# Pairwise products of 32 fields as 32x32 blocks in quarters of the array, and what is taken from them, in a DLRM tower kernel

## The diff under test

**Products.** `product` multiplies each 32x32 block on the diagonal alone: per tile 8 matmuls of 32 columns (2 halves of the depth, 4 blocks), each in its quarter of the array's columns and of PSUM's lanes, in place of 2 of 128 columns. The results need a quarter of the room in gram_ps; the rest of one bank holds the numbers for `mark` (spread_ps), which Vector reads in PSUM, and ids_bc and its copy are gone.

**Order.** The planner takes all four pairs of a unit in one step (the last four pairs are taken in twos), books 2 + 4 passes a pair for them, and never does so in two steps running. HOT_FROM is 2 in place of 3. The first unit's products are no longer put between the hot ones, one pair a step, but stand in step 5. The very last transposes are split: the last row but one, then products of pair 62, then the last row and the last two tiles.

**Slots.** `take` on Vector alone: one copy of the lower 16 of all lanes and one masked copy of the upper 16 straight from PSUM, in place of two copies on each of two engines and a masked copy. z cells: 7 on Vector, 9 on Scalar. The unit before the last: 7 cells on Pool, 9 on Scalar.

**Start.** Six transposes of the identity on Tensor before the first pair (WARM_EARLY). Vector puts together hot_number for the first hot batch (16 copies) and does the other 16, the rest of row_number and two memsets after the copy of pair 8. Sync loads table 0 when the first rows have landed, and the mask after the second transposes.

```diff
+WARM_EARLY = 6
...
-HOT_FROM = 3
+HOT_FROM = 2
...
+TURNED, PAIR_COST = 2, 4
+
+
+def group(i):
+
+    many = UNIT // 2 if i < GRAM_PAIRS - UNIT // 2 else 2
+    return list(range(i, min(i // many * many + many, GRAM_PAIRS)))
...
+def gram_passes(due):
+    return TURNED + PAIR_COST * len(due) if due else 0
...
-    due = []
-    for i in range(at, min(at + 2, GRAM_PAIRS)):
-        if not can_multiply(i, step) or 4 + 8 * (len(due) + 1) + layer_passes(step) > SHARE:
-            break
-        due.append(i)
+    due = group(at)
+    if (not all(can_multiply(i, step) for i in due) or 4 + gram_passes(due) + layer_passes(step) > SHARE
+            or any(len(g) > 2 for g in GRAMS[-1:])):
+        due = []
...
-    many = max(0, SHARE - 4 - 8 * len(due) - layer_passes(step)) // HOT_PASSES if step >= HOT_FROM else 0
+    many = max(0, SHARE - 4 - gram_passes(due) - layer_passes(step)) // HOT_PASSES if step >= HOT_FROM else 0
...
-DVE_CELLS, ACT_CELLS = CELLS[:9], CELLS[9:]
+DVE_CELLS, ACT_CELLS = CELLS[:7], CELLS[7:]
...
-        gram_ps = [psum(f"gram_ps{i}", [P, UNIT, J, F]) for i in range(2)]
+        gram_ps = [psum(f"gram_ps{i}", [P, 2 * UNIT, F]) for i in range(2)]
...
+        spread_ps = psum("spread_ps", [P, J, HF, HOT_TILES])
...
-            sp.wait_ge(transposed, 1)
+            sp.wait_ge(rows_landed[0], 16)
+            load_table(0)
+            sp.wait_ge(transposed, 2)
             sp.dma_start(upper_sb[:], takes_upper).then_inc(upper_loaded, 16)
-            load_table(0)
...
-            spread(pool, nc.gpsimd.tensor_copy, CELLS, z_pool, LAST_UNIT - 1)
+            spread(pool, nc.gpsimd.tensor_copy, DVE_CELLS, z_pool, LAST_UNIT - 1)
...
+            def take(u, tiles, products, pairs, part):
+
+                dve.wait_ge(gram_ready, pairs)
+                if u >= 2:
+
+                    dve.wait_ge(z_dve, u - 1)
+                    dve.wait_ge(z_act, u - 1)
+                nc.vector.tensor_copy(slots[:, u % 2, tiles, :], products[:, :, 0:S]).then_inc(lower_ready, 1)
                 dve.wait_ge(upper_loaded, 16)
-                dve.wait_ge(taken, times)
-                nc.vector.copy_predicated(slots[:, u % 2, tiles, 0:S], upper_sb[:, tiles, :],
-                                          slots[:, u % 2, tiles, S:F]).then_inc(slots_ready, 1)
+                dve.wait_ge(lower_ready, part)
+                nc.vector.copy_predicated(slots[:, u % 2, tiles, :], upper_sb[:, tiles, :],
+                                          products[:, :, S:F]).then_inc(slots_ready, 1)
...
-            for h in range(len(HOT)):
+            def number_hot(h):
+
                 dve.wait_ge(turned, h + 1)
                 for a in range(A):
                     for j in range(J):
                         done = nc.vector.tensor_copy(hot_number[F * a:F * a + F, h, j, :],
                                                      row_number_t[F * j:F * j + F, h, a:HOT_FIELD:A])
                 done.then_inc(hot_numbered, 1)
-            number(slice(UNIT * (FIRST + 1), TILES))
-            nc.vector.memset(ctx_sb[:], 0.0)
-            nc.vector.memset(w1c_sb[:], 0.0).then_inc(ctx_cleared, 1)
+
+            number_hot(0)
...
-                    numbers = ids_bc[:, :, f, BT * h:BT * (h + 1)]
+                    numbers = spread_ps[:, :, f, BT * h:BT * (h + 1)]
...
+                if p == UNIT:
+
+                    for h in range(1, len(HOT)):
+                        number_hot(h)
+                    number(slice(UNIT * (FIRST + 1), TILES))
+                    nc.vector.memset(ctx_sb[:], 0.0)
+                    nc.vector.memset(w1c_sb[:], 0.0).then_inc(ctx_cleared, 1)
...
-            take_blocks(dve, nc.vector.tensor_copy, (0, 1), LAST_UNIT, FIRST_SIX, GRAM_PAIRS - 1, blocks_ready)
-            take_upper(LAST_UNIT, FIRST_SIX, blocks_ready, 2 * UNITS)
-            take_blocks(dve, nc.vector.tensor_copy, (0, 1), LAST_UNIT, LAST_TWO, GRAM_PAIRS, last_blocks_ready)
-            take_upper(LAST_UNIT, LAST_TWO, last_blocks_ready, 2)
+            take(LAST_UNIT, FIRST_SIX, gram_ps[LAST_UNIT % 2][:, FIRST_SIX], GRAM_PAIRS - 1, UNITS)
+            take(LAST_UNIT, LAST_TWO, last_products, GRAM_PAIRS, UNITS + 1)
...
-            act.wait_ge(ids_spread, 1)
-            nc.scalar.copy(ids_bc[:].rearrange("p j f t -> p (j f t)"), spread_ps).then_inc(ids_bc_ready, 1)
...
-                for u in ENDED[p]:
-                    take_blocks(act, nc.scalar.copy, (2, 3), u, ALL, UNIT // 2 * (u + 1), blocks_ready)
 
                 for u in ENDED[p - 1] if p else []:
-                    if u < LAST_UNIT - 1:
-                        spread(act, nc.scalar.copy, ACT_CELLS, z_act, u)
+                    spread(act, nc.scalar.copy, ACT_CELLS, z_act, u)
...
-                    done = nc.tensor.matmul(product_ps(t), x, x, start=(k == 0), stop=(k == KD - 1))
+
+                    for j in range(J):
+                        own = x[:, F * j:F * j + F]
+                        done = nc.tensor.matmul(product_ps(t)[F * j:F * j + F, :], own, own,
+                                                start=(k == 0), stop=(k == KD - 1))
...
-                    pe.wait_ge(blocks_ready, 2 * (u - 1))
+                    pe.wait_ge(slots_ready, u - 1)
...
+            for _ in range(WARM_EARLY):
+                nc.tensor.transpose(hot_ps[:, 1, 0:N], identity[:], identity[:])
...
+            pe.wait_ge(xt_ready[1], LAST_PAIR // 2)
+            transpose(2 * LAST_PAIR).then_inc(transposed, 1)
+
             for i in range(sum(map(len, GRAMS[:LAST_PAIR])), GRAM_PAIRS - 1):
                 gram(i)
+
+            pe.wait_ge(hot_copied, HF)
+            transpose(2 * LAST_PAIR + 1).then_inc(transposed, 1)
             last_gram()
```

More of the change, by code:

```diff
@@ L186, in dlrm_tower @@
         hot_ids_apart = sbuf("hot_ids_apart", [P, J, HF, HOT_TILES])
-        ids_bc = sbuf("ids_bc", [P, J, HF, HOT_TILES])
         ones = sbuf("ones", [P, P])
@@ L194, in dlrm_tower @@
         xt = sbuf("xt", [P, XT_RING, 2, KD, P])
-        slots = sbuf("slots", [P, 2, UNIT, F])
+        slots = sbuf("slots", [P, 2, UNIT, S])
         z = sbuf("z", [P, MM, B])
@@ L337, in spread @@
             for j, q in cells:
-                held = slots[F * j:F * j + F, u % 2, :, 0:S].rearrange("p g (m q) -> p m g q", q=Q)
+                held = slots[F * j:F * j + F, u % 2].rearrange("p g (m q) -> p m g q", q=Q)
                 if b in HOT:
@@ L401, in copy_last @@
             copy(xt[:, LAST_PLACE % XT_RING, i], tile_ps(2 * LAST_PAIR + i)).then_inc(last_xt_ready[i], 1)
-        def take_blocks(engine, copy, quadrants, u, tiles, pairs, done):
-            engine.wait_ge(gram_ready, pairs)
-            if u >= 2:
-                engine.wait_ge(z_dve, u - 1)
-                engine.wait_ge(z_act, u - 1)
-            for j in quadrants:
-                held = gram_ps[u % 2][F * j:F * j + F, tiles, j, :]
-                if pairs == GRAM_PAIRS:
-                    held = xt_ps[0][F * j:F * j + F, 1].rearrange("p g (j f) -> p g j f", j=J)[:, :, j, :]
-                last = copy(slots[F * j:F * j + F, u % 2, tiles, :], held)
-            last.then_inc(done, 1)
         ALL, FIRST_SIX, LAST_TWO = slice(0, UNIT), slice(0, UNIT - 2), slice(UNIT - 2, UNIT)
@@ L438, in unit @@
             def unit(u):
-                take_blocks(dve, nc.vector.tensor_copy, (0, 1), u, ALL, UNIT // 2 * (u + 1), blocks_ready)
-                take_upper(u, ALL, blocks_ready, 2 * (u + 1))
+                take(u, ALL, gram_ps[u % 2][:, ALL], UNIT // 2 * (u + 1), u + 1)
                 if u < LAST_UNIT - 1:
@@ L553, in _ @@
             copy_last(act, nc.scalar.copy, 0)
-            act.wait_ge(slots_ready, LAST_UNIT)
-            take_blocks(act, nc.scalar.copy, (2, 3), LAST_UNIT, FIRST_SIX, GRAM_PAIRS - 1, blocks_ready)
-            take_blocks(act, nc.scalar.copy, (2, 3), LAST_UNIT, LAST_TWO, GRAM_PAIRS, last_blocks_ready)
             spread(act, nc.scalar.copy, LAST_CELLS[1], z_act, LAST_UNIT)
@@ L613, in spread_ids @@
                 pe.wait_ge(ids_apart, 2)
-                numbers = hot_ids_apart[:].rearrange("p j f t -> p (j f t)")
-                for half in range(2):
-                    done = nc.tensor.matmul(spread_ps[:, half * B:(half + 1) * B], ones[:], numbers[:, half * B:(half + 1) * B],
-                                            start=True, stop=True)
+                for half in (slice(0, J // 2), slice(J // 2, J)):
+                    done = nc.tensor.matmul(spread_ps[:, half].rearrange("p j f t -> p (j f t)"), ones[:],
+                                            hot_ids_apart[:, half].rearrange("p j f t -> p (j f t)"), start=True, stop=True)
                 done.then_inc(ids_spread, 1)
@@ L659, in z_complete @@
                 pe.wait_ge(w1_loaded, 16)
-                units = max(map(ORDER.index, range(BT // UNIT * batch, BT // UNIT * (batch + 1)))) + 1 - (batch == LAST)
-                pe.wait_ge(z_dve, units)
```

(4 more changed lines are left out.)

24 lines of the change are left out of this document (6 added, 18 removed).

## The computation

```python
e = jnp.stack([tbl_0[ids[:, 0]], ..., tbl_31[ids[:, 31]]], axis=1)   # 512 x 32 x 256
dots = jnp.einsum('bnd,bmd->bnm', e, e)
z = dots[:, iu, ju]                                   # iu < ju: 496 a sample
h = jnp.concatenate([z, dense_ctx], axis=1)           # 512 x 512
h = jnp.maximum(h @ W_top1 + b_top1, 0.0)             # W_top1 512 x 512
h = jnp.maximum(h @ W_top2 + b_top2, 0.0)             # W_top2 512 x 256
y = h @ W_top3                                        # W_top3 256 x 1
```

## Baseline

| | us |
|---|---|
| median of 3 runs | 175.37 |
| lowest, highest | 175.30, 175.48 |
| profiled execution, its own time | 174.69 |
| its span, first to last instruction | 172.8 |

### One profiled run, no edit

One profiled execution on the slowest core, in us unless ns is written; L12 is line 12 of the kernel. 1 busy time (PEld: TensorE's weight loads), 2 busy tenths in 40 slices (PEclk: granted clock), 3 DMA queues, 4 the chain that ended last, 5 costly groups with the idle time before them and its releaser, 6 DMA issues.

```text
span 172.8 us, 3163 instructions
## 1 busy us (share of the span) xinstructions
PE 152.4 (88%) x1146; PEld 139.8 (81%) x1146; DVE 96.6 (56%) x278; ACT 72.0 (42%) x190; POOL 121.4 (70%) x144
## 2 busy tenths in 40 slices
PE   0484989999999899999996999999699996995894
PEld 0233878888888799989995999999599995985892
DVE  3999228358222249899456557671928446442702
ACT  2030116424231617777545455471726535430520
POOL 3778777777777777777777777777777777774700
PEclk9998799999999999999999999999999999999999
DMA  1386948696973333434333333434343333331000
GB/s 30 91 250 185 292 138 274 174 330 188 354 210 110 97 118 91 122 96 113 103 106 106 103 113 97 118 95 118 95 115 101 103 112 104 111 96 56 6 0 0
DMA packets 11744, 22.13 MB, mean 128 GB/s; under 512 B 2582, under 2 KB 7728, under 8 KB 11601
## 3 DMA queue, kind: packets, MB, share of 16 engines
q0 software_dynamic: 5760, 15.74, 31.3%
q1 hardware_dynamic: 5969, 6.19, 11.4%
HBM read 21.92 MB, written 0.00 MB: 127 GB/s over the span
## 4 chain that ended last, share of the span: by engine, by line
PE 68%; POOL 9%; DMA 8%; DVE 5%; issue 5%; ACT 3%; SPq 0%; ACTq 0%; DVEq 0%; POOLq 0%
PE gram_ps L593 25%; PE xt_ps L567 11%; PE mlp_ps L605 9%; POOL rows L353 9%; PE hot_ps L605 7%; PE mlp_ps L669 7%; DMA rows<-in_table,hot_number 6%; PE mlp_ps L677 4%; ACT h_sb L526 2%; DVE hot_number L470 2%; PE mlp_ps L655 2%; DMA rows<-in_table,row_number 2%; DMA identity<-in_eye 1%; PE gram_ps L669 1%; DVE z L345 1%
## 5 line engine op out<-in xcount | busy, mean ns | idle before, releaser
L353 POOL DMA_INDIRECT rows<-in_table,row_number x64 | 60.7, 949 | 21.4 <-issue 18.0
L353 POOL DMA_INDIRECT rows<-in_table,hot_number x56 | 55.9, 999 | 17.1 <-issue 15.5
L567 PE MATMUL xt_ps<-identity,rows 128*128 128x128 f32 x238 | 39.2, 284 | 11.8 <-DMA rows<-in_table,row_number 10.8
L567 PEld LDWEIGHTS xt_ps<-identity,rows 128*128 128x128 f32 x238 | 28.8, 145 | 17.8 <-issue 9.2
L593 PE MATMUL gram_ps<-xt 128*128 128x128 f32 x248 | 32.7, 282 | 0.0
L593 PE MATMUL gram_ps<-hot_xt 128*128 128x128 f32 x256 | 31.6, 275 | 0.4 <-ACT hot_xt L532 0.4
L345 DVE COPY z<-slots 32x32 f32<-32x32 f32 x133 | 29.8, 224 | 2.1
L593 PEld LDWEIGHTS gram_ps<-xt 128*128 128x128 f32 x248 | 30.8, 199 | 0.0
L593 PEld LDWEIGHTS gram_ps<-hot_xt 128*128 128x128 f32 x256 | 30.0, 192 | 0.6 <-issue 0.6
L387 DVE COPY hot_xt<-xt_ps 128x512 f32<-128x512 f32 x14 | 14.7, 1047 | 24.3 <-PE xt_ps L567 24.1
L345 ACT COPY z<-slots 32x32 f32<-32x32 f32 x104 | 25.6, 246 | 4.3 <-DVE slots L424 3.1
(11 more groups left out here) (55 smaller groups left out, 94.7 us busy)
## 6 DMA issues: line engine op xcount, KB each, us to landing
hot_table<-in_table SPq DMA_DIRECT2D x3, 896.0 KB
hot_table<-in_table SPq DMA_DIRECT2D x1, 1152.0 KB
rows<-in_table,row_number POOLq DMA_INDIRECT x64, 2.8
w1z_sb<-in_w1z SPq DMA_DIRECT2D x1, 1024.0 KB, 5.2
rows<-in_table,hot_number POOLq DMA_INDIRECT x56, 2.8
w_sb<-in_w SPq DMA_DIRECT2D x1, 512.0 KB, 5.9
hot_table<-in_table SPq DMA_DIRECT2D x3, 104.0 KB
hot_table<-in_table SPq DMA_DIRECT2D x1, 98.0 KB
```

The source lines that it names most:

```text
L353: nc.gpsimd.indirect_dma_start(rows[:, n % RING, :], None, table, bass.IndirectOffsetOnAxis(ap=numbers, axis=0),).then_inc(rows_landed[n % ...
L567: done = nc.tensor.transpose(tile_ps(n)[:, k, :], rows[:, n % RING, k * P:(k + 1) * P], identity[:])
```

## A guess before measuring

Pool's 120 gathers, 1.25 us apart, plus an uncovered tail were taken as the bound. Gather stretches -2.9, landing +0.4 and tail -1.9 sum to -4.4, from 175.37 to 171.0 us; range 170.0 to 174.4.

## On the chip

| | before | after |
|---|---|---|
| median of 20 runs, us | 175.43 | 174.77 |
| lowest, highest | 174.06, 177.11 | 171.04, 177.22 |
| profiled execution, its own time | 174.69 | 174.53 |
| its span | 172.8 | 172.7 |
| last gather starts | 155.08 | 154.58 |

The account below looks back on a forecast made before the run.

Parts of the forecast that it names:

- Part 1: Pool's long gathers under one_hot's marking: reading numbers from PSUM removes their stretches, -2.9 us (bounds 0 and -2.9).
- rival (a): Pool's gathers keep their stretches because reading the indices is slow, not the port; 173.5 us, chance 0.10.
- Part 2: Whether Tensor can follow the faster Pool: no stall from the ring, +0.4 us for landing (bounds 0 and 2.0).
- U: Tensor's time for one unit of 64 matmuls, 128 passes of 32 columns; taken as 2.0 us.
- (b): Tensor's quarters go one after another, U = 4.0, Pool stands up to 2.0; 172.9 us, up to 174.5, chance 0.12.
- (c): A 32-column pass on Tensor can't hide its own load, U = 10.4; about 268 us, chance 0.11.
- Tensor idles a third of the time and Pool sets the pace: Later steps: Tensor's path would bring the last row pair at 122 us, Pool's at 155.4.
- +0.4 for the ring: Pool's gathers wait for transposes four pairs back; stall 0, +0.4 us added for rows landing under table loads.
- The 29 us less of product time bring 0 by themselves: Tensor's shorter products save no time, since Pool sets the pace.
- Other edits: Start, slots and z cells: Vector and Scalar aren't waited for at Pool's pace; 0 us.
- Part 3: Tail, from the last row's transposes (L) to the first layer: 6.06 becomes 4.1 us; -1.9 taken (bounds -1.4, -2.2).
- Rival (d): Tensor's clock falls at the end, so the first layer starts 2.3 us later; 173.3 us, chance 0.05.

Follow-up runs that it names:

- experiment 4: The changed kernel with the planner taking two pairs of tiles a step instead of four; 172.50 us, ratio to before 0.9855.
- experiment 1: The kernel before with only the marking of one_hot reading the numbers in PSUM, their copy to SBUF gone; 172.63 us, ratio 0.9858.
- experiment 8: The kernel before with numbers read in PSUM and the change's end, products still 128x128; 170.98 us, ratio to before 0.9709.
- experiment 2: The changed kernel with the numbers copied to SBUF by Scalar and read there again; 177.84 us, ratio to before 0.9995.
- experiment 6: The changed kernel with whole units, each batch's first layer one step later and third layer two steps behind relu2; 172.57 us, ratio 0.9787.
- experiment 7: experiment 4 plus 12 idle transposes in each of the last ten steps without products or layers, 6 before the last row; 170.92 us, ratio 0.9721.
- experiment 9: experiment 6 with the idle transposes of experiment 7 added near the end; 174.12 us, ratio to before 0.9948.
- experiment 5: The changed kernel with 256 unused 32x32 products (512 passes) on Tensor ahead of the first transposes; one execution, 182.83 us.

## Looking back

### Why the prediction was right, and where it wasn't

**The bound.** Right: Pool sets the time wherever Tensor keeps up, with 120 gathers 1.25 us apart. In experiment 4 Pool isn't stopped once, and in experiments 1 and 8, with Tensor 88% and 89% busy, the ring stops it for some 0.7 and 1.0 us in all.

**Part 1, -2.9.** Right. Its last gather would have started at 151.9 without later stops, 155.08 - 2.9 = 152.2 was forecast. The bound of 0, and rival (a) with it, are out by experiments 1 and 2.

**Part 2, the size of U.** Right for a unit by itself. Timeline of Tensor in after:

```profile
23.06 1.87 PE L592 MATMUL gram_ps<-xt 128*32 128x32 f32 x128
24.87 0.66 PE L571 MATMUL xt_ps<-identity,rows 128*128 128x128 f32 x4
```

128 passes from 23.06 to 24.87 are 1.8 us, 14 ns each, where 2.0 was taken; (b)'s and (c)'s mechanisms are out. But a unit in which a packet ends can take longer, 3.2 us from 64.72 to 67.90 and 4.2 from 55.31 to 59.48, and the last is above the 4 us that the prediction named as a sign of being wrong. The rule cited there, a floor of about 25 ns between matmuls from the Trainium skill ("TensorE: Matmul & The Clock Gate", § Wait — 56ns, not 53.3ns?), does not hold for four quarters in turn.

**Part 2, "Tensor idles a third of the time and Pool sets the pace", and +0.4 for the ring.** This step failed. I added Tensor's work (122 us of path; the 54.4 us from which that sum starts comes from no row, and a few us either way would not have changed the comparison) and compared it with Pool's 155.4, as if idle time could always be spent on catching up. Tensor works in order, and its path has waits that no sum of passes shows: 15.2 us at the first and third layers, since a unit now comes at once and its 3 us of slots and z stand on Vector and Scalar ahead of what the layers need; 8.8 us of gaps where a packet of 256 instructions is used up; and 36.7 us of span (six windows) at the granted clock of 0.50, where eight passes of transposes take 1.97 us in place of 1.09. Together they make Tensor late by all of the ring's slack: with the first of the three cut to 5.8 us Pool's stops fall to 0.9 us (experiment 6), with the first two nearly gone there are none (experiment 4). What it cost: the last gather starts at 154.58 in place of 152.6 (2.7 us of stops where I had put 0.4, less 0.3 gained elsewhere), 2.0 us; and the last row's transposes are 5.25 us behind it in place of the 2.85 that I had kept from before, since Tensor is still late, 2.4 us. That is the 4.4. "The 29 us less of product time bring 0 by themselves" was still kind: experiment 2 has all of it and stands at 0.9995, experiment 8 has none of it and is as fast as any. (By the prediction's own numbers it would be 16 units x (3.6 - 2.0) = 25.6 us, not 29; nothing hangs on it.)

**Other edits, nothing.** Nothing stands against it for the start, where Pool is first held at 60.86; wrong for "Vector and Scalar are not waited for at Pool's pace": they are, for 15.2 us, by Tensor.

**Part 3, -1.9.** Right: L + 4.11 in place of L + 6.06, and the last 8.8 us stayed. Between experiments 1 and 8 the end is worth 1.7 us by the medians, or 2.6 by the ratios (0.9858 and 0.9709).

**Rival (d).** Its mechanism is there, but not where I put it. I weighed the clock for the last 5 us and called them dense; it fell six times, first at 59.5, and the sixth time beyond 150 us, which the prediction had named as a sign of being wrong (this window of after, in the order us, busy us of each engine, clock, DMA share, GB/s):

```profile
151.70:158.40 6.70, 5.81 (x148) 4.51 (x152) 2.17 (x7) 1.61 (x6) 2.92 (x4) 0.50 0.30 87
```

It was back at 1.00 when the last row's transposes began, so in after the tail itself didn't pay. Where it does, in experiment 4, filling gains 1.6 to 2.4 us in all and 1.45 in the stretch for which I gave 2.3.

**The number.** That 172.9 lies in the range is not the mechanism's merit: Part 1 and Part 3 came out as forecast, Part 2 did not, and the range reached up to 174.4 for the sake of (b), slow quarters, which is not what happened.

**What stays open.** How the 1.9 us between 171.0 and the 172.9 of the ratio, or the 3.8 to after's median, divide between the layers' waits, the instructions and the clock isn't shown; they may well make each other worse. Moving the layers gives 1.2 to 2.2; no kernel was made with the gaps for instructions alone removed. Nor was the new split of slots and z cells (slots on Vector alone, nine z cells on Scalar in place of seven) tried by itself. Why a stretch with 9.33 us busy in 13.50 had the clock at 0.50 throughout, as this window of after shows, was not taken apart either:

```profile
124.40:137.90 13.50, 9.33 (x159) 7.86 (x160) 4.39 (x15) 5.15 (x20) 8.70 (x10) 0.50 0.35 103
```

### What to carry to other kernels

Where one engine sets the pace and another has slack, count the other's in-order waits as well as its work: what comes in larger pieces makes everything behind it on the helping engines late, and the slack is spent there. Before a faster form of an operation that isn't the bound is put in, try the small edits beside it alone; here one input moved to PSUM and a reordered end gave as much as any kernel tried (175.9 to 171.0 us), with the old products. Idle transposes that hold the clock were worth it right before an uncovered tail (experiment 7), and cost their full time where the engine was behind (experiment 9).

### What the hardware showed that I had not expected

The instruction queue brings packets of 16 KB, and their number fits one for each 256 of Tensor's instructions (21 packets for 5376 instructions, 9 for 2292, 25 for the 6400 of experiment 5). When passes of 14 ns use one up in 1.8 us, Tensor stops: gaps of 1.5 to 2.4 us every 128 passes in a long row (experiment 5), 8 gaps and 8.8 us in after between 55 and 158. That the next packet isn't there yet is the reading that fits; the packets' own times were not looked at. With rows of 64 passes and waits for data between them (experiment 4) no such gap is left in the list of what Tensor waited for.

Matmuls of 32 columns in the four quarters in turn, each with its own load, start every 14 ns in the unit at 23.06, although each takes far longer by itself (groups of after: busy us, mean ns of one, idle before):

```profile
L592 PE MATMUL gram_ps<-xt 128*32 128x32 f32 x992 | 14.3, 211 | 1.2 <-issue 0.9
L592 PEld LDWEIGHTS gram_ps<-xt 128*32 128x32 f32 x992 | 12.1, 121 | 4.1 <-issue 3.6
```

A gather beside a tensor_tensor with two inputs in SBUF took up to 1.96 us in before and 2.26 in experiment 2, where others take 0.95; with one of the inputs in PSUM those beside it took 0.94 to 0.96 (after, experiment 1).
